# Splitting expert weights on ScalarE and VectorE in place of GpSimd, and placing matmul operands at equal offsets modulo 512 bytes

### What is the reference?

```python
x = x + tanh(g_xattn[0]) * xattn0(layernorm(x), ctx, mask)
x = x + tanh(g_ffn[0]) * bitlinear_ffn(layernorm(x), w1, w2, w3)
x = x + tanh(g_xattn[1]) * gqa_attention(layernorm(x), ctx, ...)   # 16 heads, 4 kv heads of 128

# the last block, on xf = layernorm(x).reshape(1024, 256)
w, idx = gate(xf, gate_w)                       # 6 of 32 experts
c = zeros((T, E)).at[arange(T)[:, None], idx].add(w)
g = einsum('td,eid->tei', xf, w11)              # 32 experts, inner size 128
u = einsum('td,eid->tei', xf, w33)
act = silu(g) * u
y = einsum('tei,te,edi->td', act, c, w22)
shared = silu(xf @ sw1.T) * (xf @ sw3.T) @ sw2.T   # inner size 256: two "experts" with weight 1
x = x + tanh(g_ffn[1]) * (y + shared)
```

### What does the change do?

Only the first four experts are still split by GpSimd. From the fifth on (x = 4 to 33), ScalarE makes the hi part with a Copy activation and VectorE the lo part with a subtraction, in the halves w = 0 and w = 2 of the pair before, behind that half's own work. The loops of ScalarE and VectorE over pairs are unrolled by two, as the ring places alternate. Besides, gap tiles are put into SBUF, so that the named tiles start at a given offset modulo 512 bytes: 0 for nearly all, 192 for wo. The gaps cost a few hundred bytes each; no tile changes its size.

```diff
+        gaps = itertools.count()
+
+        def place(residue, stage=es):
+            gap = (residue - -(-nc.sbuf_base // 32) * 32) % 512
+            if gap:
+                sb(f"gap{next(gaps)}", [P, gap // 4], F32, stage)
...
+        place(0)
         wq_p = pair("wq", [P, KD, NH * DH])
+        place(192)
         wo_p = pair("wo", [P, NH, D])
+        place(0)
         kvw_at = nc.sbuf_base
...
+        place(0)
         W1_p = pair("W1", [P, 1, EW])
...
         with ExitStack() as stage:
+            place(0, stage)
             bat_at = nc.sbuf_base
...
+                place(0, part)
                 KT = pair("KT", [P, NG, 4 * P], part)
...
+                place(0, part)
                 qt_at = nc.sbuf_base
...
+                place(0, part)
                 paT = pair("paT", [P, 4, GW], part)
...
             with ExitStack() as part:
+                place(0, part)
                 hT = sb("hT", [P, 2, 512], F32, part)
...
# GpSimd
-            split_expert(1, 0, 2, False)
-            split_expert(1, 1, 3, False)
-            with pool.Fori(1, N // 2) as q:
-                for r in range(4):
-                    split_expert(2 * q + r // 2, r % 2, r)
-            split_expert(N - 1, 0, 0)
-            split_expert(N - 1, 1, 1)
+            split_expert(1, 0, 2)
+            split_expert(1, 1, 3)
...
# ScalarE
-            with act.Fori(1, N - 1) as i:
+            def expert_hi(i, e, r):
+                act.wait_ge(s_exp[e], 16 * (i + 1))
+                act.wait_ge(y_done, 4 * i - 5 + e)
+                nc.scalar.activation(ring[r][0][:, 0, :], W[:, e, :], ACT.Copy).then_inc(wx_hi, 1)
+
+            def pair_of_experts(i, r):
                 for v in range(4):
                     silu(4 * i + v, v % 2)
                     high(4 * i + v, v % 2, False)
+                    if v % 2 == 0:
+                        expert_hi(i + 1, v // 2, (r + 2 + v // 2) % 4)
+
+            pair_of_experts(1, 2)
+            with act.Fori(1, N // 2) as q:
+                pair_of_experts(2 * q, 0)
+                pair_of_experts(2 * q + 1, 2)
...
# VectorE
+            def expert_rest(i, e, r):
+                x = 2 * i + e
+                v.wait_ge(w_split, x)
+                v.wait_ge(wx_hi, x - 3)
+                rest(cut(ring[r], every, 0, every), W[:, e, :]).then_inc(w_split, 1)
...
-            with v.Fori(1, N - 1) as i:
+            def pair_of_experts(i, r):
                 for w in range(4):
                     half(i, w)
+                    if w % 2 == 0:
+                        expert_rest(i + 1, w // 2, (r + 2 + w // 2) % 4)
+
+            pair_of_experts(1, 2)
+            with v.Fori(1, N // 2) as q:
+                pair_of_experts(2 * q, 0)
+                pair_of_experts(2 * q + 1, 2)
```

More of the change, by code:

```diff
@@ L3 @@
+import itertools
 from contextlib import ExitStack
@@ L279, in build @@
         w_hi = sem("w_hi")
+        wx_hi = sem("wx_hi")
         gate_done = sem("gate_done")
@@ L513, in attention @@
                             pool.wait_ge(q_done, UB * B)
-                            split_expert(0, 0, 0, False)
+                            split_expert(0, 0, 0)
                         elif j == 6:
-                            split_expert(0, 1, 1, False)
+                            split_expert(0, 1, 1)
                         elif j == 7:
@@ L522, in norm_power, with split_expert @@
                 nc.gpsimd.tensor_tensor(rstd[:, lo:hi], ve[:, lo:hi], minus_half[:, lo:hi], ALU.pow).then_inc(rstd_ready, 1)
-            def split_expert(i, e, r, again=True):
+            def split_expert(i, e, r):
                 x = 2 * i + e
@@ L527, in split_expert @@
                 pool.wait_ge(s_exp[e], 16 * (i + 1))
-                if again:
-                    pool.wait_ge(y_done, 4 * i - 5 + e)
                 link(nc.gpsimd.tensor_tensor(parts[0][:, 0, :], W[:, e, :], numbers[:, 0:1].to_broadcast([P, EW]), ALU.mult), w_hi, x + 1)
```

### What did one profiled run look like?

The page is one execution under the profiler, slowest core; times in us unless marked ns, Lnnn a source line. Parts: engine busy times, 40 slices in busy tenths (PEclk is TensorE's granted clock), DMA queues, the critical chain, the costliest instruction groups (busy, mean ns, idle before and its releaser), DMA issues.

```text
span 917.6 us, 12030 instructions
## 1 busy us (share of the span) xinstructions
PE 766.2 (84%) x3764; PEld 591.4 (64%) x3764; DVE 637.4 (69%) x1092; ACT 391.0 (43%) x785; POOL 423.6 (46%) x420
## 2 busy tenths in 40 slices
PE   3605646599989999899989888988899989998998
PEld 2503323477776777677766776766677767776786
DVE  3896934567885679667796766666766776677645
ACT  1203313466655666567655555432222222222222
POOL 3065004455784559555793565343433443344330
PEclk9857758799999999999999999989999999999999
DMA  7312000000000000000001000123332333323321
GB/s 259 135 46 91 1 11 12 1 1 1 1 1 12 0 0 0 0 11 0 0 0 35 1 1 1 35 60 106 109 109 91 91 109 109 93 90 109 109 68 47
DMA packets 25885, 44.90 MB, mean 49 GB/s; under 512 B 3776, under 2 KB 10496, under 8 KB 25600
## 3 DMA queue, kind: packets, MB, share of 16 engines
q1 hardware_dynamic: 24320, 43.98, 15.1%
q10 hardware_dynamic: 1536, 0.56, 0.2%
HBM read 43.35 MB, written 1.18 MB: 49 GB/s over the span
## 4 chain that ended last, share of the span: by engine, by line
PE 54%; DVE 30%; ACT 6%; issue 5%; DMA 2%; SPq 1%; POOL 1%; DVEq 0%; ACTq 0%
PE ps L761 11%; PE ps L763 11%; PE ps L762 11%; DVE aT_lo L1292 4%; PE ps L975 3%; DVE hT L1551 3%; PE ps L913 3%; PE ps L987 3%; PE ps L1045 3%; PE ps L914 3%; PE ps L915 3%; DVE nmx L1382 3%; DVE paT_lo L1292 2%; PE ps L1021 2%; DVE aT L1325 1%
## 5 line engine op out<-in xcount | busy, mean ns | idle before, releaser
L530 POOL TENSOR_TENSOR W_hi<-kst,numbers 128x768 fp32r<-128x768 f32 x34 | 51.0, 1501 | 169.6 <-PE ps L915 169.6
L506 POOL TENSOR_TENSOR pa<-pa,rin 128x384 f32<-128x384 f32 (+1 forms) x64 | 62.4, 975 | 129.7 <-DVE rin L1400 129.7
L1292 DVE TENSOR_TENSOR aT_lo<-aT,aT_hi 128x512 fp32r<-128x512 f32 x68 | 87.4, 1285 | 47.3 <-ACT aT_hi L722 47.2
L722 ACT ACTIVATE aT_hi<-aT 128x512 fp32r<-128x512 f32 x68 | 43.0, 632 | 160.3 <-DVE aT L1325 160.3
L763 PE MATMUL ps<-lnT_hi,W_lo 128*128 128x512 f32 x272 | 108.4, 399 | 0.0
L761 PE MATMUL ps<-lnT_hi,W_hi 128*128 128x512 f32 x272 | 108.3, 398 | 0.0
L762 PE MATMUL ps<-lnT_lo,W_hi 128*128 128x512 f32 x272 | 108.1, 398 | 0.0
L617 ACT ACTIVATE pa<-ps,nbq,qsc 128x384 f32<-128x384 f32 (+1 forms) x128 | 91.8, 728 | 8.9 <-DVE nbq L1389 8.9
L1551 DVE TENSOR_TENSOR hT<-hT,cb 128x512 f32<-128x512 f32 x64 | 63.8, 996 | 43.8 <-ACT hT L716 43.0
L611 ACT ACTIVATE paT_hi<-ps 128x512 fp32r<-128x512 f32 x112 | 62.6, 597 | 69.0 <-PE ps L1045 68.8
L1292 DVE TENSOR_TENSOR paT_lo<-ps,paT_hi 128x512 fp32r<-128x512 f32 x112 | 73.5, 682 | 19.8 <-ACT paT_hi L611 19.6
(11 more groups left out here) (237 smaller groups left out, 1926.8 us busy)
## 6 DMA issues: line engine op xcount, KB each, us to landing
cb<-c_rows SPq DMA_DIRECT2D x64, 256.0 KB, 3.4
kst<-in_experts SPq DMA_DIRECT2D x34, 384.0 KB, 4.0
stag<-in_wq SPq DMA_DIRECT2D x2, 1024.0 KB, 8.4
stag<-in_wo SPq DMA_DIRECT2D x2, 1024.0 KB, 5.5
X<-in_x SPq DMA_DIRECT2D x4, 256.0 KB, 4.8
ctxT<-in_ctxT_in SPq DMA_DIRECT2D x1, 1024.0 KB, 12.7
ctx_sb<-in_ctx_in SPq DMA_DIRECT2D x1, 1024.0 KB, 15.6
ctB<-in_ctxT_in SPq DMA_DIRECT2D x4, 256.0 KB, 2.6
```

The source lines that it names most:

```text
L506: nc.gpsimd.tensor_tensor(pa[:, s, i, 0:n], pa[:, s, i, 0:n], rin[:, s, i:i + 1].to_broadcast([P, n]), ALU.mult).then_inc(pn_done, 1)
L1292: return nc.vector.tensor_tensor(parts[1], src, parts[0].bitcast(F32), ALU.subtract)
```

### What were the times without the change?

| what | value |
|---|---|
| time, median of 3 runs | 915.38 us (914.0 to 916.62) |
| the profiled execution: its own time, and its span | 919.41 us, 917.6 us |
| PE busy | 766.2 us (84%) |
| DVE busy | 637.4 us (69%) |
| POOL busy | 423.6 us (46%) |
| ACT busy | 391.0 us (43%) |
| chain that ended last | PE 54%, DVE 30%, ACT 6%, issue 5% |
| expert products up, L761 / L762 / L763, 272 each | mean 398 / 398 / 399 ns |
| expert products down, L913, 136 | 55.8 us, mean 411 ns, idle before them 21.0 us, released by DVE aT_lo L1292 |
| POOL splits, W_hi L530 and W_lo L531, 34 each | 51.0 us (mean 1501 ns), 68.6 us (mean 2019 ns) |
| PE clock granted between 640 and 918 us | 1.00 in each stretch of 40 us |

### What happened to the run time?

New time over old: 0.9652, so faster.

| | before | after |
|---|---|---|
| time, median (lowest to highest, 6 runs each) | 916.13 us (914.0 to 917.84) | 883.75 us (882.75 to 886.05) |
| ratio of the times, 95% interval | | 0.9652 (0.9633 to 0.967) |
| the profiled execution: its own time, its span | 919.41 us, 917.6 us | 883.42 us, 881.6 us |
| first aT multiply of the expert stage begins at | 597.15 us | 594.29 us |
| first to fifth aT multiply (the four halves of the first pair) | 27.36 us | 22.53 us |

The kernel is 32.4 us faster. The profiled execution of before lies 3 us above its median, so the two traces show 36.0 us: 2.9 before the expert stage, 4.8 in its first four halves, 28.3 in the 63 halves behind them, nothing at the end. The starts are those of the 68 multiplies aT<-hT,ps, one for each half.

A forecast was written before the change was run, and what follows sets the result against it. The prediction took PE to bound the expert stage, stopped only by waits for aT_lo. From 915.4 us it took off 19.2 us for the stall and 1 us for the offsets, giving 895 us, between 885 and 902 us.

The forecast's parts named there:

- The bound, and the cause of PE's wait: Expert stage: PE sets the time, idling only before a half's first down product, for aT_lo on DVE while GpSimd splits.
- The added work on ScalarE and VectorE: Expert stage: added copy at most 0.95 us, subtraction 1.04 us; 0.03 us delay against 1.80 us slack, so none reaches PE.
- The size of the stall: Expert stage, PE's wait for aT_lo: 0.64 us an expert, times 30 experts, 19.2 us saved.
- The offsets: Tile places modulo 512 bytes: 1 ns on some 1700 products gives 1.7 us, taken as 1 us saved.
- the further case: Should the offsets matter more: 5 ns a product would save 8 us further.
- The sum: Whole kernel: 915.4 - 19.2 - 1 = 895 us, between 885 and 902 us.
- The rival of the prediction: Expert stage: split lands fully on the half's chain, 30 experts cost 40 us more, 956 us; chance of slower 0.03.

### Why the time fell further than predicted

**Main cause.** GpSimd's splits held DVE still, and through aT_lo they held PE; taking 30 of 34 splits off GpSimd alone made the kernel 27.5 us faster (889.04 against 916.54 us). Putting two GpSimd instructions of the same form back per expert, on data that nobody uses, took the time of the changed kernel to 913.03 us. The rest came from the place of the operands: the gap tiles alone, without the move of the splits, gave 5.2 us (911.35 us).

**The bound, and the cause of PE's wait: right.** The prediction said that PE sets the time of the expert stage and stands still only for aT_lo while GpSimd works. After the change PE is busy for 40.00 of 40 us, and its idle time before the first down product is 0.9 us, from 21.0. The Trainium skill, in "SBUF — State Buffer", section "Who interferes with whom", states that a VectorE instruction with two SBUF inputs contends with a GpSimd instruction that reads SBUF, and that the later of the two blocks fully. The traces agree: with the dead GpSimd work 1.93 to 2.28 us in place of 0.69 for the two-SBUF-input forms behind GpSimd, and 0.69 us for the form with an input in PSUM.

**The added work on ScalarE and VectorE: right.** The prediction bounded it by 0.95 and 1.04 us and held that it stays off PE's path. It took 0.83 and 0.96 us, and aT_lo is ready 1.63 us ahead of PE.

**The size of the stall: mis-sized, 19.2 us where the splits alone brought 27.5.** The prediction took the listed idle time, 14.1 us in 22 experts or 0.64 us an expert, which is one stop of 1.28 us for a pair of experts, and priced all 30 splits, 15 pairs, by it. That leaves out what a stop costs around the gap. The timeline of the kernel before, over one stop:

```profile
736.34 0.40 PE L763 MATMUL ps<-lnT_hi,W_lo 128*128 128x512 f32 x1
738.01 0.51 PE L913 MATMUL ps<-aT_hi,W_hi 128*128 128x512 f32 x1 [1.27 <-DVE aT_lo L1292]
738.36 0.40 PE L914 MATMUL ps<-aT_lo,W_hi 128*128 128x512 f32 x1
```

From the last product ahead of the gap to the second behind it are 2.02 us; two steps of 0.233 us would be 0.47. The stop costs 1.55 us, not 1.27: the idle time is counted from the modelled end of a product that overlaps the next, and the first product after the gap takes 0.35 us until its successor starts. The halves (from one aT multiply to the next) tell the same: 5.65, 4.44, 4.01 and 4.18 us, 18.28 a pair of experts, against 4 x 4.186 = 16.74 without stops, 1.54 us a pair. The trace of before has 13 such stops, which make 20.1 us. The first two of the 63 halves, behind the longer stop told of next, fell by another 1.6 us (2.79 and 5.56 us to 3.78 and 2.94). That is the 21.7 us by which the 63 halves fell with the splits alone moved.

The last of the 15 pairs stopped PE not at all, so its 1.28 us were counted for nothing, which hid a part of the error. There GpSimd came second, and it was GpSimd that stood still:

```profile
878.24 0.69 DVE L1551 TENSOR_TENSOR hT<-hT,cb 128x512 f32<-128x512 f32 x1 [1.33 <-ACT hT L716]
...
878.30 2.34 POOL L531 TENSOR_TENSOR W_lo<-kst,W_hi 128x768 fp32r<-128x768 f32 x1
```

**The first pair: missed.** The prediction priced all 30 splits alike. The first two of them fell into the choice of the experts on DVE, where two small TENSOR_SCALAR instructions stood still as well, and PE stood idle for 4.30 us there, not 1.28. The kernel before, then the kernel with the splits alone moved:

```profile
617.08 2.17 POOL L531 TENSOR_TENSOR W_lo<-kst,W_hi 128x768 fp32r<-128x768 f32 x1
617.47 1.82 DVE L1358 TENSOR_SCALAR kt<-gpick 128x32 f32<-128x32 f32 x1
...
621.26 1.83 POOL L531 TENSOR_TENSOR W_lo<-kst,W_hi 128x768 fp32r<-128x768 f32 x1
...
621.40 0.29 DVE L1369 TENSOR_REDUCE csum<-c 128x4 f32<-128x128 f32 x1
...
621.72 0.18 DVE L1370 RECIPROCAL csum<-csum 128x4 f32<-128x4 f32 x1
...
621.94 1.18 DVE L1371 TENSOR_SCALAR csum<-csum 128x4 f32<-128x4 f32 x1
```

```profile
614.61 0.17 DVE L1364 TENSOR_SCALAR kt<-gpick 128x32 f32<-128x32 f32 x1
...
617.43 0.17 DVE L1377 TENSOR_SCALAR csum<-csum 128x4 f32<-128x4 f32 x1
```

Not every DVE instruction on SBUF stands still: the TENSOR_REDUCE and the RECIPROCAL, with their input in SBUF, ran in 0.29 and 0.18 us beside GpSimd. The half that ends there fell from 9.94 to 6.27 us, 3.7 us.

Another 1.0 us of the first four halves (8.59 to 7.56 us) is also gone with the offsets alone, where GpSimd still splits. It is PE's clock: behind an idle stretch of 3.1 us the granted clock stood at the lower of its two levels (1.2 GHz) longer in the traced execution of before. The windows of before, then of the kernel with the offsets alone:

```profile
603.00:606.00 3.00, 3.00 (x12) 2.24 (x11) 2.10 (x2) 1.43 (x2) 2.92 (x3) 0.50 0.52 178
```

```profile
603.00:606.00 3.00, 3.00 (x14) 2.19 (x14) 0.00 (x0) 2.03 (x3) 1.03 (x1) 1.00 0.31 61
```

At 0.50 the 512-column products start 427 ns apart. No run shows that the change has a part in this.

**The offsets: priced at 1 us, worth about 5.** Four ring places hold the split weights in turn. The prediction held that the down products of ring places 2 and 3, with equal offsets already, step at the same 0.23 us as the rest, and let 1 ns a product stand. A timeline read to 10 ns over a few products can't show 6 ns. Over hundreds of starts the up products fell from 233.1 to 226.8 ns and the down products from 231.2 to 227.2 ns; with GpSimd at rest that is 262.1 - 255.5 = 6.6 us in 63 halves (about 18 x 63 products at 5.8 ns), and the time fell by 5.3 us (889.04 to 883.75). In the attention, query products stepped at 232.2 ns before and 227.8 after, score products of 512 columns at 231.5 and 228.1; those of 384 columns got slower, 172.4 to 176.4 ns, and the value products stayed at 230. What the prediction named as the further case, 5 ns a product for 8 us more, is close to what happened. Ring places 2 and 3 did step a little faster than the others before (230.9 and 229.0 ns against 233.1 and 232.0), yet not at 227; see below.

**The sum.** 19.2 + 1 us were forecast from a start of 915.4 us, to 895 us with 885 as the lower bound; 883.75 us lies below it. The missing pieces are 2.5 us of stall in the 63 halves (21.7 against 19.2), 3.7 us in the first pair and about 4 us of offsets, together 10 of the 11.3 us between forecast and time; the rest is no more than the spread of single runs, 3 us. By the runs, the splits alone brought 27.5 us where 19.2 were forecast; 21.7 us of them lie in the 63 halves, 3.7 in the first pair, 1.0 in the clock, and the last 1.1 us stay unexplained.

**The rival of the prediction**, the split in full on the chain of a half for 40 us more, did not occur: no half of the loop is longer than 4.09 us.

**What stays open.** lnT is the moving operand of the up products. With lnT at 224 bytes past the weights, modulo 512, the up products step at 233.5 ns, at 256 bytes at 226.4 ns, and with all tiles at 96 at 226.4 ns. For the up products this fits a rule that the two operands should differ by a multiple of 128 or of 256 bytes; 512 is out by the run at 256, and 64 is out because ring place 1 lay 192 bytes off lnT before and stepped at 232.7 ns. The value products don't fit it: their operands lay 320 bytes apart before and at equal offsets after, and they stepped at 229.8 and 230.0 ns. Nor do the down products, which slowed to 231.7 ns when only lnT had moved, which none of their operands is. How one group of products slows the other, and why 384-column products prefer another offset, was not tried.

### What carries over to other kernels?

A VectorE instruction with two inputs in SBUF stands still behind a GpSimd instruction of the kind seen here, whatever that works on, and small TENSOR_SCALAR instructions did too (1.82 and 1.18 us for 0.17); where VectorE feeds the engine that sets the time, the same work is cheaper on VectorE and ScalarE themselves, if they have time left (here 0.96 and 0.83 us an expert, of which PE saw nothing). Price a stop of PE from start to start of the products around it (1.55 us), not by the listed idle time (1.27 us). In a stage in which PE never idles, average the start distance over a hundred products: 6 ns of 233 were worth 5 us, and gaps of a few hundred bytes between tiles brought them.

### What did the runs show of the hardware that was not expected?

- The step of a 512-column fp32r product at a granted clock of 1.00 can depend on where its two SBUF operands lie against each other: for the up products 226.4 to 226.8 ns with a difference of 0 or 256 bytes, 233.5 ns with 224. Both operands at 96 bytes past a multiple of 512 is as good as both at 0.
- Products whose own operands lie equal still slowed from 227 to 231.7 ns when the products between them had unequal ones.
- For 384 columns the order is turned round: 176.4 ns with equal offsets, 172.4 ns with 320 bytes, modulo 512, between them.
- TENSOR_SCALAR instructions of DVE on 4 or 32 elements a partition, 0.17 us long, took 1.18 and 1.82 us beside GpSimd; a TENSOR_REDUCE and a RECIPROCAL beside it were not held.
